# A two-layer graph attention kernel: source scores gathered as three bf16 parts, sign bits worked on VectorE, eight-step one-hots, a sixteen-deep gather ring, unrolled projections

### What is the reference?

```python
    for l in range(2):
        xj, xi = x[src], x[dst]
        h = leaky_relu(concat([xj, rf, xi]) @ A1_w[l] + A1_b[l], 0.2)
        alpha = segment_softmax(h @ A2_w[l] + A2_b[l], dst, n)
        gate = sigmoid(edge_conf * G_w[l] + G_b[l])
        msg = (alpha * gate)[:, None] * ((xj @ Wv_w[l] + Wv_b[l]) * rf)
        x = relu(segment_sum(msg, dst, n) + x @ W0_w[l] + W0_b[l])
...
    neigh_mean = segment_sum(x[src], dst, n) / max(deg, 1)
    h = relu((x + neigh_mean) @ W + b)
```

### What does the change do?

The source table's row becomes 320 words in place of 256: three bf16 parts of the score (192 words) and the f32 value (128 words). The parts are made in `node_tables` by GpSimd. In attention three bf16 matmuls with a bf16 identity replace the f32 one. The gather ring holds 16 steps in place of 8. Row keys and one-hots are loaded and made for 8 steps at a time. ScalarE's absolute value goes, and VectorE's multiplication by a sign becomes one bitwise operation straight from PSUM; the factor 0.4 moves into ScalarE's sum. In `node_tables` the loop is unrolled, with four PSUM banks, no staging copy, the casts of the destination parts on ScalarE and stores of two blocks at a time. Some small f32 matmuls become transposes.

```diff
+SCORE_W = 3 * D // 2
+ROW = SCORE_W + D
+HALF = 2 * GROUP
+RING = GPB * GROUP
...
+            act.activation(C.ident_h[:, :], C.ident[:, :], ACT.Copy).then_inc(halved, 1)
...
-            done(dve.tensor_scalar(signs[:, :], C.a2_row[:, :], 0.0, 0.8, ALU.is_ge, ALU.mult))
-            done(dve.tensor_scalar(C.a2_sign[:, :], signs[:, :], -0.4, None, ALU.add))
+            done(dve.tensor_scalar(C.a2_sign[:, :], C.a2_row[:, :].bitcast(I32), -0x80000000, None, ALU.bitwise_and))
...
-        out = K.sb("out", [P, 4, 4, D])
-        rest = K.sb("rest", [P, 2, D])
+        out = K.sb("out", [P, 2, 2, 4, D])
+        src_rest = K.sb("src_rest", [P, 2, D])
+        dst_rest = K.sb("dst_rest", [P, 2, D])
+        src_parts = K.sb("src_parts", [P, 2, 2, 3, D], BF16)
         xt_ps = [K.ps(f"xt_ps{i}", [P, P]) for i in range(2)]
-        out_ps = [K.ps(f"out_ps{i}", [P, 4 * D]) for i in range(2)]
+        out_ps = [K.ps(f"out_ps{i}", [P, 4 * D]) for i in range(4)]
...
+            for i in range(pairs):
+                two = slice(2 * i, 2 * i + 2)
+                sp.wait_ge(biased, 2 * i + 2)
+                sp.dma_start(sources[:, two, SCORE_W:ROW], out[:, i % 2, :, 1, :].bitcast(I32)
+                             ).then_inc(stored[i % 2], 16)
+                sp.dma_start(own[:, two, :], out[:, i % 2, :, 3, :]).then_inc(stored[i % 2], 16)
+                sp.wait_ge(src_split, 4 * i + 4)
+                sp.dma_start(sources[:, two, 0:SCORE_W],
+                             src_parts[:, i % 2, :, :, :].rearrange("p n s d -> p n (s d)").bitcast(I32)
+                             ).then_inc(stored[i % 2], 16)
...
+        @block.tensor
+        def _(pe):
+            pe.wait_ge(loaded, 96)
+            for i in range(BLOCKS + 1):
+                if i < BLOCKS:
+                    if i >= 2:
+                        pe.wait_ge(copied, i - 1)
+                    pe.transpose(xt_ps[i % 2][:, :], C.acc[:, i, 0:D], C.ident[:, :]).then_inc(turned, 1)
+                if i >= 1:
+                    pe.wait_ge(copied, i)
+                    if i == 1:
+                        pe.wait_ge(folded, 1)
+                    if i >= 5:
+                        pe.wait_ge(biased, i - 4)
+                    pe.matmul(out_ps[(i - 1) % 4][:, :], xt[:, (i - 1) % 2, :],
+                              w[:, :, :].rearrange("p f d -> p (f d)"), start=True, stop=True).then_inc(projected, 1)
...
+            def cast_dst(i):
+                act.wait_ge(biased, 2 * i + 2)
+                act.activation(C.node_q[:, 2 * i:2 * i + 2, 0, :], out[:, i % 2, :, 2, :], ACT.Copy
+                               ).then_inc(dst_cast, 1)
+
+            def cast_dst_rest(i):
+                act.wait_ge(dst_left, i + 1)
+                act.activation(C.node_q[:, 2 * i:2 * i + 2, 1, :], dst_rest[:, :, :], ACT.Copy).then_inc(dst_cast, 1)
+
+            for i in range(BLOCKS):
+                act.wait_ge(turned, i + 1)
+                if i >= 2:
+                    act.wait_ge(projected, i - 1)
+                act.activation(xt[:, i % 2, :], xt_ps[i % 2][:, :], ACT.Copy).then_inc(copied, 1)
+                if i % 2 == 1 and i >= 5:
+                    cast_dst_rest(i // 2 - 2)
+                    cast_dst(i // 2 - 1)
+                elif i == 3:
+                    cast_dst(0)
+            cast_dst_rest(pairs - 2)
+            cast_dst(pairs - 1)
+            cast_dst_rest(pairs - 1)
...
+            for i in range(pairs):
+                a = i % 2
+                pool.wait_ge(biased, 2 * i + 2)
+                if i >= 1:
+                    pool.wait_ge(src_split, 4 * i)
+                if i >= 2:
+                    pool.wait_ge(stored[a], 48 * (i // 2))
+                pool.tensor_copy(src_parts[:, a, :, 0, :], out[:, a, :, 0, :]).then_inc(src_split, 1)
+                pool.wait_ge(src_split, 4 * i + 1)
+                pool.tensor_tensor(src_rest[:, :, :], out[:, a, :, 0, :], src_parts[:, a, :, 0, :], ALU.subtract
+                                   ).then_inc(src_split, 1)
+                pool.wait_ge(src_split, 4 * i + 2)
+                pool.tensor_copy(src_parts[:, a, :, 1, :], src_rest[:, :, :]).then_inc(src_split, 1)
+                pool.wait_ge(src_split, 4 * i + 3)
+                pool.tensor_tensor(src_parts[:, a, :, 2, :], src_rest[:, :, :], src_parts[:, a, :, 1, :], ALU.subtract
...
+            def add_bias(i, n):
+                b = 2 * i + n
+                dve.wait_ge(projected, b + 1)
+                if i >= 2:
+                    dve.wait_ge(stored[i % 2], 48 * (i // 2))
+                    dve.wait_ge(src_split, 4 * (i - 1))
+                    dve.wait_ge(dst_done, i - 1)
+                dve.tensor_tensor(out[:, i % 2, n, :, :], out_ps[b % 4][:, :].rearrange("p (f d) -> p f d", d=D),
                                   bias[:, :, :], ALU.add).then_inc(biased, 1)
 
-            def emit(i, at, used):
-                add_bias(i, 0, at, used)
-                remainder(i - 2, 2 - at)
-                add_bias(i, 1, at, used)
-                middle(i - 2)
-                high(i, at)
-                low(i - 2)
-
-            assert BLOCKS % 4 == 2
-            add_bias(0, 0, 0, 0)
-            add_bias(0, 1, 0, 0)
-            high(0, 0)
-            with dve.Fori(0, BLOCKS // 4) as two_pairs:
-                i = two_pairs * 4
-                emit(i + 2, 2, two_pairs * 32 + 32)
-                emit(i + 4, 0, two_pairs * 32 + 32)
-            remainder(BLOCKS - 2, 0)
-            middle(BLOCKS - 2)
-            low(BLOCKS - 2)
+            def subtract_high(i):
+                if i >= 1:
+                    dve.wait_ge(dst_done, i)
+                dve.wait_ge(dst_cast, 2 * i + 1)
+                dve.tensor_tensor(dst_rest[:, :, :], out[:, i % 2, :, 2, :], C.node_q[:, 2 * i:2 * i + 2, 0, :],
+                                  ALU.subtract).then_inc(dst_left, 1)
+
+            def subtract_middle(i):
+                dve.wait_ge(dst_cast, 2 * i + 2)
+                dve.tensor_tensor(C.node_q[:, 2 * i:2 * i + 2, 2, :], dst_rest[:, :, :],
+                                  C.node_q[:, 2 * i:2 * i + 2, 1, :], ALU.subtract).then_inc(dst_done, 1)
+
+            for i in range(pairs):
+                add_bias(i, 0)
+                if i >= 1:
+                    subtract_high(i - 1)
+                add_bias(i, 1)
+                if i >= 1:
+                    subtract_middle(i - 1)
+            subtract_high(pairs - 1)
+            subtract_middle(pairs - 1)
...
-        row_sb = K.sb("row_sb", [P, 2, GROUP, 2, P], BF16)
-        got = K.sb("got", [P, 2, GROUP, 2, D])
-        hot = K.sb("hot", [P, 2, 4, GROUP, P], BF16)
-        bent = K.sb("bent", [P, GROUP, D])
+        row_sb = K.sb("row_sb", [P, 2, HALF, 2, P], BF16)
+        got = K.sb("got", [P, RING, ROW], I32)
+        hot = K.sb("hot", [P, 2, 4, HALF, P], BF16)
+        bent = K.sb("bent", [P, 2, GROUP, D])
...
+        got_v = got[:, :, SCORE_W:ROW].bitcast(F32)
+        got_p = got[:, :, 0:SCORE_W].bitcast(BF16)
...
+                    for h in range(2):
+                        waits(sp, hot_ready, k * 2 + (h - 1))
+                        sp.dma_start(row_sb[:, h, :, :, :].rearrange("p s f e -> p (s f e)"),
+                                     over_partitions(C.row_tab[bass.ds(k * BATCH + h * HALF, HALF), :]
                                                      .rearrange("(a s) w -> a (s w)", a=1))
-                                     ).then_inc(rows_in[g % 2], 16)
-                        if norm and g == 1:
+                                     ).then_inc(rows_in[h], 16)
...
-                    wait_alone(pool, msg_ready, k * GPB + (g - 1), passed)
+                    wait_alone(pool, msg_ready, k * GPB + (g + 1 - GPB), passed)
                     for j in range(GROUP):
-                        n = g % 2 * GROUP + j
+                        n = g * GROUP + j
                         pool.indirect_dma_start(
-                            got[:, g % 2, j, :, :].rearrange("p f d -> p (f d)"), None, C.source_tab,
-                            bass.IndirectOffsetOnAxis(ap=index[:, par, g * GROUP + j:g * GROUP + j + 1], axis=0)
-                        ).then_inc(got_in[n], 16)
+                            got[:, n, :], None, C.source_tab,
+                            bass.IndirectOffsetOnAxis(ap=index[:, par, n:n + 1], axis=0)).then_inc(got_in[n], 16)
...
-                        pe.wait_ge(hot_ready, grp + 1)
+                        if g % 2 == 0:
+                            pe.wait_ge(hot_ready, k * 2 + (g // 2 + 1))
                         waits(pe, msg_ready, grp - 1)
+                        waits(pe, straight_summed, grp - 1)
                         for j in range(GROUP):
+                            at = g % 2 * GROUP + j
 
                             for n, pack in enumerate(RELP):
-                                pe.matmul(z_ps[g % 2][:, j, :], hot[:, g % 2, pack, j, :],
```

(115 more changed lines are left out.)

9 lines of the change are left out of this document (removed).

### What does the profiler show before the change?

The page is one execution under the profiler, slowest core; times in us unless marked ns, Lnnn a source line. Parts: engine busy times, 40 slices in busy tenths (PEclk is TensorE's granted clock), DMA queues, the critical chain, the costliest instruction groups (busy, mean ns, idle before and its releaser), DMA issues. The chain is left out here.

```text
span 7930.5 us, 194551 instructions
## 1 busy us (share of the span) xinstructions
PE 6038.0 (76%) x46725; PEld 5005.7 (63%) x46725; DVE 5353.8 (68%) x15840; ACT 3711.5 (47%) x19399; POOL 4926.4 (62%) x5032
## 2 busy tenths in 40 slices
PE   1589999999999958999999999996155555555554
PEld 0278888888888835888888888885133333333332
DVE  3878888888888877888888888887533333333334
ACT  0367777777777744777777777775000000000002
POOL 0066667666666614766666666663277777777771
PEclk9999999999999979999999999997555555555556
DMA  5344454445445434455445444454322222222223
GB/s 122 104 129 140 138 140 138 137 139 140 137 140 140 135 106 139 137 140 141 137 139 139 141 138 138 139 138 122 101 53 53 53 53 53 53 53 53 53 53 107
DMA packets 709911, 894.58 MB, mean 113 GB/s; under 512 B 326064, under 2 KB 455000, under 8 KB 709848
## 3 DMA queue, kind: packets, MB, share of 16 engines
q0 software_dynamic: 214032, 548.99, 25.0%
q1 hardware_dynamic: 495815, 344.88, 16.0%
HBM read 824.24 MB, written 68.91 MB: 113 GB/s over the span
## 5 line engine op out<-in xcount | busy, mean ns | idle before, releaser
L927 POOL DMA_INDIRECT a_got<-source_tab,a_index x3328 | 3323.6, 999 | 1514.0 <-issue 1002.2
L964 PE MATMUL a_z_ps<-rel_tabs,a_hot 128*128 128x256 bf16 x16640 | 2387.2, 275 | 55.6 <-DVE a_hot L1069 39.9
L1331 PE MATMUL s_sum_ps<-s_got,s_sel 128*128 128x129 f32 x3328 | 1148.2, 478 | 1125.4 <-DVE s_sel L1347 910.7
L1313 POOL DMA_INDIRECT s_got<-h_tab,s_index x1664 | 1584.4, 952 | 509.9 <-issue 434.4
L1331 PEld LDWEIGHTS s_sum_ps<-s_got,s_sel 128*128 128x128 f32 x3328 | 800.9, 318 | 1472.6 <-DVE acc L1357 705.3
L964 PEld LDWEIGHTS a_z_ps<-rel_tabs,a_hot 128*128 128x128 bf16 x16640 | 1466.6, 98 | 253.4 <-issue 64.1
L1357 DVE TENSOR_TENSOR acc<-acc,s_sum_ps 128x129 f32 x1664 | 481.9, 290 | 1332.3 <-PE s_sum_ps L1331 1215.6
L1069 DVE TENSOR_SCALAR a_hot<-a_row_sb,iota_part 128x512 bf16<-128x512 bf16 x3336 | 1234.6, 371 | 183.1 <-DMA a_row_sb<-row_tab 182.5
L974 PE MATMUL a_z_ps<-a_got,ident 128*128 128x128 f32 x6656 | 1079.0, 292 | 256.0 <-DMA a_got<-source_tab,a_index 249.0
L1015 ACT ACTIVATE a_msg<-a_msg,a_wgt 128x128 f32<-128x128 f32 x3328 | 1064.4, 403 | 155.6 <-DVE a_wgt L1139 155.6
L1101 DVE SCALAR_TENSOR_TENSOR acc<-acc,a_shrink,a_sum_ps 128x129 f32 x3328 | 1109.9, 334 | 9.3 <-DVE acc L1101 2.4
(11 more groups left out here) (194 smaller groups left out, 5218.7 us busy)
## 6 DMA issues: line engine op xcount, KB each, us to landing
a_row_sb<-row_tab SPq DMA_DIRECT2D x834, 256.0 KB
a_got<-source_tab,a_index POOLq DMA_INDIRECT x3328
s_got<-h_tab,s_index POOLq DMA_INDIRECT x1664, 2.5
source_tab<-n_out SPq DMA_DIRECT2D x196, 128.0 KB, 1.7
own_tab<-n_out SPq DMA_DIRECT2D x196, 64.0 KB, 1.5
m_own<-own_tab SPq DMA_DIRECT2D x28, 448.0 KB, 3.7
a_gate<-gate_tab SPq DMA_DIRECT2D x416, 8.0 KB
skip_tab<-l_other SPq DMA_DIRECT2D x1, 6272.0 KB
```

The lines of the kernel that those rows point to most:

```text
L927: pool.indirect_dma_start(got[:, g % 2, j, :, :].rearrange("p f d -> p (f d)"), None, C.source_tab, bass.IndirectOffsetOnAxis(ap=index[:, ...
L964: pe.matmul(z_ps[g % 2][:, j, :], hot[:, g % 2, pack, j, :], C.rel_tabs[:, n, :, :].rearrange("p f d -> p (f d)"), start=(n == 0 and j % 2 ...
L1313: pool.indirect_dma_start(got[:, g, j, 0:D], None, C.h_tab, bass.IndirectOffsetOnAxis(ap=index[:, par, n:n + 1], axis=0)).then_inc(got_in[ ...
L1331: mm = pe.matmul(sum_ps[j // 2][:, j % 2, 0:AW], sel[:, g % 2, j, :], got[:, g, j, :], start=True, stop=True)
```

### How long did it take before?

| | before |
|---|---|
| median of 3 runs | 7909.92 us (7897.73 to 7918.28) |
| profiled execution, span | 7930.5 us |
| PE busy | 6038.0 us, 76% |
| PEld busy | 5005.7 us, 63% |
| VectorE (DVE) busy | 5353.8 us, 68% |
| ScalarE (ACT) busy | 3711.5 us, 47% |
| GpSimd (POOL) busy | 4926.4 us, 62% |

### Did it help?

Change in run time: -1.8%.

| | before | after |
|---|---|---|
| median of 4 runs | 7908.57 us | 7758.66 us (7757.95 to 7763.98) |
| ratio, 95% interval | | 0.9821 (0.9805 to 0.9837) |
| profiled execution, span | 7930.5 us | 7757.0 us |

The change is faster by 150 us; the interval is clear of 1 and stays just short of 2%. 430 us had been forecast.

The account below looks back on a forecast made before the run. TensorE paced attention, with GpSimd the next limit at 5.20 us a group. Groups falling from 5.78 to 5.30 us would save 400 us and the projections 30 us, giving 7480 us, between 7390 and 7680.

Parts of the forecast that it names:

- TensorE waited for gathers, held by messages two groups earlier, and a longer ring removes that: Attention's window read: nearly all TensorE idling, 49 us in 1000, precedes the identity matmuls; the longer ring removes these waits.
- twelve bf16 identity matmuls save 0.44 us a group, so TensorE alone comes to 4.85 us: Attention, TensorE: identity matmuls take about 0.67 us instead of 1.11; a group without waits falls from 5.27 to 4.85 us.
- ScalarE's and VectorE's parts don't pace the loop, so a group comes to 5.30 us: Attention: engines don't mesh fully, so a group falls from 5.78 to 5.30 us, saving 400 us over 832 groups.
- messages come no later, as the message multiplication already waited for ScalarE's sums: Attention, VectorE: the new bitwise operation waits for ScalarE's four sums, as the multiplication behind it already did; no delay.
- GpSimd limits at 5.20 us a group: Attention, GpSimd: 0.999 us for a gather plus 0.300 us of issue make 1.30 us, 5.20 us a group.
- the projections give 30 us: Projections: moving casts off VectorE may give 15 us a layer, though GpSimd's four-operation chain may take that back.
- The feared way to the other side: Attention, GpSimd: longer rows make its gather part 1.25 us, 6.2 us a group, about 8260 us in all; slower: chance 0.10.

### Why was the prediction wrong?

**Main cause of the measured outcome.** The longer gather ring carries the gain. On the kernel before, the ring of 16 steps alone took it from 7909.11 to 7766.35 us, a ratio of 0.9817, where the whole change gave 0.9821 (7758.66 us). With the ring put back to 8 and all else changed, the kernel took 8108.45 us, slower than before by 2.5%. All the other parts together so gave almost nothing net: against the run with the ring alone they make attention 106 us shorter (two layers), the projections 78 us longer and the neighbour sum 18 us longer. Which of the parts gives the 106 us wasn't separated. Of the 279 us by which the forecast missed, about 140 are attention (400 forecast, 260 measured) and 108 the projections (30 gained in the forecast, 78 lost).

**Right: TensorE waited for gathers, held by messages two groups earlier, and a longer ring removes that.** The wait ahead of the identity matmuls went from 49.1 us to 0.0 in 1000 us. With the ring alone half of it stayed (28.0 us), as GpSimd was then full.

**Wrong in size: twelve bf16 identity matmuls save 0.44 us a group, so TensorE alone comes to 4.85 us.** The sum set a pitch (0.056 us for 128 columns) against a busy time (1.11 us) that runs on past the start of the next work. Measured alike, from the start of the identity matmuls to the start of the next work, the f32 ones take 0.94 us (1509.71 to 1510.65 in the kernel before) and the bf16 ones 0.67 us (1506.72 to 1507.39 after): 0.27 us. It also started from one group of 5.27 us, where TensorE was busy for 5.47 us a group on the mean of 1000 us. After the change that mean is 5.12 us, not 4.85; both means count the modelled end of the last matmul ahead of a wait and so are upper bounds.

**Wrong: ScalarE's and VectorE's parts don't pace the loop, so a group comes to 5.30 us.** It came to 5.48. TensorE's own work fell, from 5.47 to 5.12 us busy a group, and what it saved turned in part into waits. Its message sums (the matmuls that add up messages) need VectorE's additions of the group before, which take the earlier sums out of PSUM; these stand in VectorE's queue behind the bitwise operation and the message multiplication; and the bitwise operation waits for ScalarE's four straight sums (of the rows of the pre-activations), which wait for TensorE's pre-activations. The trace shows both ends: 47.6 us of TensorE ahead of the message sums and 149.7 us of VectorE ahead of the bitwise operation in 1000 us. With three of ScalarE's four sums left out, TensorE's wait fell to 19.7 us. With half the gathers left out as well, so that GpSimd couldn't hold the kernel, these three sums were worth 200 us (7747.88 to 7548.02 us), which shows that the chain paces it.

**Wrong: messages come no later, as the message multiplication already waited for ScalarE's sums.** From the end of the identity matmuls to the end of the message multiplication it took 2.48 us before and 2.78 us after (means over 1000 to 2000 us, from the starts and ends in the traces). VectorE's groups in that window, two lines of the kernel before and then two of the kernel after:

```profile
L1108 DVE TENSOR_TENSOR a_bent<-a_bent,a_sign 128x512 f32<-128x512 f32 x173 | 119.8, 692 | 72.1 <-ACT a_bent L1049 69.1 <-issue 0.6
L1118 DVE TENSOR_TENSOR a_msg<-a_got,a_z_ps 128x512 f32<-128x512 f32 x173 | 118.1, 683 | 44.1 <-ACT a_unread L1052 43.0 <-issue 1.1
```

```profile
L1129 DVE SCALAR_TENSOR_TENSOR a_bent<-a_z_ps,a_sign 128x512 int32<-128x512 int32 x182 | 125.5, 689 | 153.6 <-ACT a_unread L1073 149.7
...
L1139 DVE TENSOR_TENSOR a_msg<-a_got,a_z_ps 128x512 f32<-128x512 f32 x182 | 123.1, 676 | 0.0
```

Before, the multiplication by the sign waited for the absolute value alone and ran beside the four sums. After, the bitwise operation waits for the sums and then stands between them and the message multiplication: 0.89 us from the last sum to the start of that multiplication, where it was 0.13. Dropping the absolute value lets the sums start 0.46 us earlier, which doesn't make up for it. In a loop of several engines the chain has to become shorter too when TensorE does; here its part behind TensorE became longer.

**Wrong in size: GpSimd limits at 5.20 us a group.** That took a gather's mean of 0.999 us from a kernel in which GpSimd often waited. When it was kept full, a gather took 1.057 us (with three of the four sums left out) and 1.101 us (with the ring alone), which with the issue is 5.40 and 5.49 us a group. This second limit lay just behind the loop. Three of the four sums left out gave 63 us, half the gathers left out 11 us, both together 211 us.

**Wrong in sign: the projections give 30 us.** They cost 39 us in each layer, 78 us in all, 3.2 us for a pair of blocks. The output and the parts were double-buffered, and VectorE stood until the store of the parts had landed (34.4 us of 100). With four buffers for both that wait was gone, a pair took 2.56 us, and the kernel 7718.56 us. VectorE and GpSimd's chain of four operations were then both full; which of them sets the 2.56 us wasn't separated. The prediction named that chain, but as something that would only take back a small gain.

Its reading of the stage was off as well: it took VectorE as busy for 112 of 150 us at a clock of 0.75, in a window that begins 72 us before the projections of layer 1. In their own bounds, before the change, the clock is 0.99 and VectorE is busy for 114 of 118 us:

```profile
2921.70:3039.40 117.70, 106.26 (x291) 42.89 (x290) 114.35 (x287) 50.74 (x191) 0.00 (x0) 0.99 0.50 160
```

After the change VectorE is busy for 99.8 us there, so the 15 us that moving its casts was to give did leave VectorE; the new wait cost more.

**The feared way to the other side did not come.** A row a quarter longer was to make GpSimd's part of a gather a quarter longer, 1.25 us. The median gather went from 0.949 to 0.957 us.

**Why the change doesn't start VectorE's operation beside ScalarE's sums.** Both read the same PSUM tile, and in both kernels VectorE's reads of it wait until ScalarE's are done. The Trainium skill, PSUM — Partial Sum Buffer, "PSUM bank collisions raise a hardware error", says that two engines must not access one PSUM bank at once in the same quadrant (32 partitions), reads included; no run here shows it. For that reason an overlap of the two wasn't tried.

**Open.** With the ring put back to 8 a group took 5.87 us against 5.78 before. By the traces the later message is the part of that loop that grew (0.27 us in two groups, where the identity matmuls gave back 0.15), but no run takes it away alone. What holds TensorE for the last 0.2 us of the 5.24 us a group, with both the sums and the gathers cut, was not isolated either.

### What carries over to other kernels?

When the pacing engine gets faster, follow each of its waits round the loop to itself and add up the chain, not only the busy time of the others; and look for the second limit close behind, by cutting both. Take an engine's limit from a stretch in which it is full: here a gather's mean was 1.00 us where GpSimd often waited and 1.06 to 1.10 us where it was full. Take a group's length as the mean of many groups, and a stage's load from the stage's own bounds. When a table is made by a longer chain and a second store, count its buffers against the time until that store has landed: here two buffers cost 32 us a layer against four.

### What did the hardware show that was not expected?

The length of GpSimd's gather goes with what VectorE does at the same time. The median was 0.95 to 0.96 us in all runs, but some gathers take 1.2 to 2.2 us. Of the gathers between 1000 and 1400 us that overlap VectorE's selector comparison (two inputs in SBUF), 37% were longer than 1.05 us before, 31% after and 75% with the ring alone; of those that don't overlap it 7%, 6% and 9%. After the change none that overlapped the bitwise operation, which reads PSUM, was longer. The Trainium skill, GPSIMD Engine Reference, "1. Specifications", says that GpSimd shares its SBUF interfaces with VectorE and contends with instructions that have two SBUF inputs; these counts agree. They are a coincidence in time read from the traces, not an experiment. VectorE's side shows in the projections of layer 0: its two subtractions, each with two inputs in SBUF, took 0.42 us with GpSimd idle (before) and 0.764 us beside GpSimd's full chain (after, with four buffers). This too is a coincidence in time; by these numbers, work that moves from VectorE to GpSimd can lengthen what stays.
